# First node rows and edge tables in one block, the mixing branch spread over two edge layers

## The edit

The tables, the weights of the first layer and the first nodes' graph rows are made in one block, the nodes in lots of seven tiles. Keys, values and their products leave it. They are made inside the edge layers 0 and 1, four of the eight heads in each, in 49 units, one in every second group. The other weights, the centring of the key and value weights and the mixing branch's matrix come at the starts of the edge layers (the matrix at that of layer 2). The first indices of a layer are loaded in the block before it. The clearing of the sums of layer 0 moves into the first block.

```diff
+MIX_LAYERS = 2
+HALF = INNER // MIX_LAYERS
+HALF_HEADS = MH // MIX_LAYERS
+assert SLOTS * NT < NG - SLOTS
 EXPERTS = 8
...
+def edge_steps(eng, l, step, tail):
+
+    units = NT if l < MIX_LAYERS else 0
+    rounds = (NG - tail) // SLOTS
+    for n in range(SLOTS):
+        step(n, n, units > 0 and n == 0)
+    def loop(start, end, mixes):
+        with eng.Fori(start, end) as i:
+            for u in range(SLOTS):
+                step(i * SLOTS + u, u, mixes and u == 0)
+
+    if units:
+        loop(1, units - 1, True)
+        for u in range(SLOTS):
+            step((units - 1) * SLOTS + u, u, u == 0)
+    loop(max(units, 1), rounds, False)
+    for n in range(rounds * SLOTS, NG):
+        step(n, n % SLOTS, False)
+
+
...
+def prologue(nc, T, x, src_t, W, al, ar, dst_last, dst_groups):
...
+                def stats(n):
+                    dve.wait_ge(x_in[n % S], 16 * (n // S + 1))
+                    for t in range(G):
+                        s = dve.bn_stats(st[:, t, :], xs[:, n % S, t, :])
+                    s.then_inc(stat, 1)
+                    dve.wait_ge(stat, 2 * n + 1)
+                    for t in range(G):
+                        s = dve.bn_aggr(mv[:, n * G + t, :], st[:, t, :])
+                    s.then_inc(stat, 1)
+                    dve.wait_ge(stat, 2 * n + 2)
+                    dve.tensor_scalar(sd[:, n * G:(n + 1) * G].unsqueeze(2), mv[:, n * G:(n + 1) * G, 1:2], EPS, None,
+                                      ALU.add).then_inc(var_ready, 1)
+
+                def inverse(n):
+                    one = slice(n * G, (n + 1) * G)
+                    dve.wait_ge(rooted, n + 1)
+                    link(dve.reciprocal(inv[:, one], inv[:, one]))
+                    dve.scalar_tensor_tensor(shift[:, one], mv[:, one, 0], -1.0, inv[:, one], ALU.mult, ALU.mult
+                                             ).then_inc(inv_ready, 1)
+
+                dve.wait_ge(w_loaded, 48)
+                weight_rows(dve, link, T, 0, w_in, a_in, prod)
+                done["weights"] = count[0]
+                stats(0)
+
                 dve.wait_ge(loaded, 16)
                 link(dve.tensor_scalar(last[:, :], last[:, :], 7, None, ALU.arith_shift_right))
...
+                stats(1)
+                inverse(1)
+                stats(2)
+                stats(3)
+                inverse(2)
                 dve.wait_ge(gathered, CH * 16)
...
+                dve.wait_ge(er_out, CHUNKS)
+                split_er(dve, T, tmp[:, :, :], T.split, 0)
...
+                for n in range(CHUNKS):
+                    at = slice(n * G * P, (n + 1) * G * P)
+                    pool.wait_ge(xt_out, LOTS * (n + 1))
+                    pool.dma_start(T.xt_d[at, :].rearrange("(t p) f -> p t f", p=P), xt[:, n % 2, :, :]
+                                   ).then_inc(xt_stored[n % 2], 16)
+                    pool.wait_ge(row_out, G * (n + 1))
+                    pool.dma_start(T.rows_d[0][at, :].rearrange("(t p) r -> p t r", p=P), rows[:, n % 2, :, 0:ROW]
+                                   ).then_inc(row_stored[n % 2], 16)
+                    pool.tensor_copy(T.er[:, n * G:(n + 1) * G, :], rows[:, n % 2, :, ROW:EXT]).then_inc(er_out, 1)
+                    if n == 1:
+                        pool.memset(T.acc[:, :], 0.0).then_inc(T.acc_cleared, 1)
+                for u in range(2):
+                    pool.wait_ge(xt_stored[u], 16 * slot_total(CHUNKS, u, 2))
...
+                for n in range(S):
+                    load(n)
+                root(0)
+                norm(0)
+                for n in range(CHUNKS):
+                    if n + 1 < CHUNKS:
+                        root(n + 1)
+                    for k in range(LOTS):
+                        copy_xt(n, k)
+                        if k > 0:
+                            copy_rows(n, k - 1)
+                        elif n > 0:
+                            copy_rows(n - 1, LOTS - 1)
+                        if k == 1 and n + 1 < CHUNKS:
+                            norm(n + 1)
+                        if n == CHUNKS - 2:
+                            copy_locs(k)
+                    if n + S < CHUNKS:
+                        load(n + S)
+                copy_rows(CHUNKS - 1, LOTS - 1)
...
+                for i in range(IDX):
+                    sp.dma_start(T.idx[:, i, :], src_t[:, i * SET:(i + 1) * SET]).then_inc(T.idx_in[i % 3], 16)
...
+            def variances(n):
+
+                m = unit(n)
+                need(dve, S.kv_squared, m + 1)
+                dve.tensor_reduce(S.var[:, :].unsqueeze(2), S.kv[:, :].rearrange("p (h d) -> p h d", d=MD), AX.X,
+                                  ALU.add).then_inc(S.kv_summed, 1)
+                need(dve, S.kv_summed, m + 1)
+                dve.tensor_scalar(S.var[:, :], S.var[:, :], 1.0 / MD, EPS, ALU.mult, ALU.add).then_inc(S.var_ready, 1)
+
+            def scale_values(n):
+
+                m = unit(n)
+                need(dve, S.kv_rooted, m + 1)
+                dve.reciprocal(S.dev[:, :], S.dev[:, :]).then_inc(S.dev_ready, 1)
+                need(dve, S.dev_ready, m + 1)
+                dve.tensor_tensor(S.wt[:, :], S.dev[:, 0:HALF_HEADS], S.dev[:, HALF_HEADS:2 * HALF_HEADS], ALU.mult
+                                  ).then_inc(S.wt_ready, 1)
+                need(dve, S.wt_ready, m + 1)
+                dve.tensor_tensor(S.kv[:, HALF:2 * HALF].rearrange("p (h d) -> p h d", d=MD),
+                                  S.kv_ps[:, HALF:2 * HALF].rearrange("p (h d) -> p h d", d=MD),
+                                  S.wt[:, :].unsqueeze(2).to_broadcast([P, HALF_HEADS, MD]), ALU.mult
+                                  ).then_inc(S.values_ready, 1)
+
+            def add_dots(n):
+
+                m = unit(n)
+                need(dve, S.dots_done, m + 1)
+                one = dots[:, l * HALF:(l + 1) * HALF]
+                dve.tensor_tensor(one, one, S.kv_ps[:, 0:HALF], ALU.add).then_inc(S.dots_added, 1)
+
...
+            def logits(n, u, mixes=False):
...
+                if mixes:
+                    add_dots(n - 2)
                 need(dve, S.arrived, LOTS_ALL * l + last + 1)
...
+            def step(n, u, mixes=False):
                 has = lambda k: not isinstance(n, int) or 0 <= n + k < NG
                 nxt, nxt2 = (u + 1) % GS, (u + 2) % GS
+                if mixes:
+                    variances(n)
...
+                if mixes:
+                    scale_values(n)
...
+            dve.wait_ge(T.acc_cleared, l + 1)
             if l == 0:
                 dve.memset(S.ends, NEG).then_inc(S.carried, 1)
                 dve.wait_ge(S.carried, 1)
+                clear()
+            dve.wait_ge(S.early_in, early_in)
+            if l == 0:
+                late_weights()
+            if l < MIX_LAYERS:
+                centre()
+            else:
+                mix_matrix()
+            S.early_links.append(links[0])
             one_hot_t(0, 0)
             logits(0, 0)
             step(-1, GS - 1)
-            steps(dve, NG, GS, step, tail=2)
+            edge_steps(dve, l, step, tail=2)
             dve.wait_ge(S.added, GV * (N0 + NG))
 
...
+            def mix(n):
+
+                m = unit(n)
+                i = uses(n, 0, SLOTS)
+                need(act, S.kv_done, m + 1)
+                nc.scalar.activation(S.kv[:, :], S.kv_ps[:, :], ACT.Square).then_inc(S.kv_squared, 1)
+                if not isinstance(n, int) or i + 1 < NT:
+                    act.dma_start(S.xt[:, :], T.xt_d[bass.ds(i * P + P, P), :]).then_inc(S.xt_in, 16)
+                need(act, S.kv_summed, m + 1)
+                nc.scalar.activation(S.kv[:, 0:HALF], S.kv_ps[:, 0:HALF], ACT.Copy).then_inc(S.keys_ready, 1)
+                need(act, S.var_ready, m + 1)
+                nc.scalar.activation(S.dev[:, :], S.var[:, :], ACT.Sqrt).then_inc(S.kv_rooted, 1)
+                nc.scalar.activation(S.nothing[:, :], T.one[:, :], ACT.Exp).then_inc(T.passed, 1)
+
...
+            def step(n, u, mixes=False):
                 nxt = (u + 1) % GS
                 if not isinstance(n, int) or n + 1 < NG:
                     one_hot(n + 1, nxt, 0)
                     one_hot(n + 1, nxt, 1)
+                if mixes:
+                    mix(n)
+                if not isinstance(n, int) or n + 1 < NG:
+                    rescale(n + 1, nxt)
                     weights_of(n + 1, nxt)
-                    rescale(n + 1, nxt)
                     one_hot(n + 1, nxt, 2)
                     one_hot(n + 1, nxt, 3)
 
+            early_loads()
             step(-1, GS - 1)
-            steps(act, NG, GS, step, tail=GS)
+            edge_steps(act, l, step, tail=GS)
 
...
+            def keys_values(n):
+
+                m = unit(n)
+                need(pe, S.xt_in, 16 * (m + 1))
+                need(pe, S.centred, FC * (l + 1))
+                need(pe, S.dots_added, m)
+                pe.sem_inc(T.passed, 1)
+                for c in range(FC):
```

(171 more changed lines are left out.)

494 lines of the change are left out of this document (165 added, 329 removed).

## The program it belongs to

```python
xn = _layernorm(x)                       # x: (6250, 256)
h = x_l @ W[l]                           # three graph layers, 8 heads of 32
e = leaky_relu((h . al)[src] + (h . ar)[dst], 0.2)
m = segment_max(e, dst)
ex = exp(e - m[dst])
out = segment_sum(h[src] * ex / segment_sum(ex, dst)[dst], dst) + b
...
q, k, v = split(xn @ Wqkv.T)             # mixing branch, 8 heads of 64
k, v = _inst_norm_lastdim(k), _inst_norm_lastdim(v)
dots = einsum('bhnd,bhne->bhde', k, v)   # summed over all 6250 nodes
mix = (einsum('bhnd,bhde->bhne', q, dots) / n) @ Wout.T + bout
x = x + graph(xn) + mix
x = x + moe(_layernorm(x))               # 8 experts, top 2
```

## Baseline

| | |
|---|---|
| time, median of 3 runs | 7585.36 us (7583.81 to 7586.41) |
| time of the profiled execution | 7586.06 us |
| its span | 7584.5 us |
| POOL (GpSimd) busy | 5023.7 us, 66% |
| DVE (VectorE) busy | 4810.0 us, 63% |
| PE (TensorE) busy | 4805.0 us, 63% |
| ACT (ScalarE) busy | 3206.8 us, 42% |
| DMA, mean over the span | 137 GB/s |
| granted TensorE clock, mean | 0.788 of full |

### One profiled run, no edit

The page is one execution under the profiler, slowest core; times in us unless marked ns, Lnnn a source line. Parts: engine busy times, 40 slices in busy tenths (PEclk is TensorE's granted clock), DMA queues, the critical chain, the costliest instruction groups (busy, mean ns, idle before and its releaser), DMA issues. The chain is left out here.

```text
span 7584.5 us, 125425 instructions
## 1 busy us (share of the span) xinstructions
PE 4805.0 (63%) x22426; PEld 3458.0 (46%) x22427; DVE 4810.0 (63%) x11726; ACT 3206.8 (42%) x8684; POOL 5023.7 (66%) x5187
## 2 busy tenths in 40 slices
PE   4946666666666666666666666566666666667765
PEld 2534444444444444444444444444444444444455
DVE  5746666666666566666666666566666666665434
ACT  2434444444444344444444444444444444442122
POOL 1167777777777377777777776577777777773343
PEclk9977878887788787787778787777777877776578
DMA  2145555555555355555555554444444444444235
GB/s 71 67 123 151 156 150 149 154 152 152 149 154 152 103 153 152 151 155 152 149 153 152 152 155 119 124 136 140 136 136 137 139 137 135 137 140 120 71 103 181
DMA packets 584998, 1042.19 MB, mean 137 GB/s; under 512 B 199866, under 2 KB 374438, under 8 KB 584618
## 3 DMA queue, kind: packets, MB, share of 16 engines
q0 software_dynamic: 247808, 697.34, 34.2%
q1 hardware_dynamic: 330574, 336.19, 14.7%
q10 hardware_dynamic: 6364, 6.40, 0.2%
HBM read 916.66 MB, written 122.68 MB: 137 GB/s over the span
## 5 line engine op out<-in xcount | busy, mean ns | idle before, releaser
L691 POOL DMA_INDIRECT g_rows<-rows_d,idx x4848 | 4726.8, 975 | 1564.9 <-issue 1424.4
L995 PE MATMUL sum_ps<-weighted,hot 128*128 128x264 f32 x10848 | 3447.7, 465 | 10.7 <-DVE weighted L836 3.7
L995 PEld LDWEIGHTS sum_ps<-weighted,hot 128*128 128x128 f32 x10848 | 2355.2, 232 | 463.4 <-issue 73.5
L907 ACT ACTIVATE square<-row,neg_loc 128x128 f32<-128x128 f32 x5424 | 1737.0, 391 | 175.7 <-PEq L593 26.8
L836 DVE TENSOR_TENSOR weighted<-g_rows,ex_ps 128x1024 f32<-128x1024 f32 x1356 | 1620.3, 1216 | 177.2 <-ACT ex_ps L923 177.2
L958 PE MATMUL turn_ps<-ident,e 128*128 128x128 f32 x339 | 154.5, 456 | 2172.3 <-DVE e L770 2172.3
L923 ACT ACTIVATE ex_ps<-below_m 128x128 f32<-128x128 f32 x339 | 95.3, 281 | 3167.0 <-DVE below_m L827 3167.0
L958 PEld LDWEIGHTS turn_ps<-ident,e 128*128 128x128 f32 x339 | 61.1, 180 | 2307.8 <-issue 1210.0
L910 ACT ACTIVATE hot<-square,one 128x512 f32<-128x512 f32 x1356 | 978.8, 722 | 153.9
L764 DVE TENSOR_TENSOR pre<-g_rows,er_ps 128x32 f32<-128x32 f32 x1356 | 215.7, 208 | 1023.2 <-POOLq L675 793.6
L854 DVE TENSOR_TENSOR acc<-acc,sum_ps 128x264 f32 x1356 | 575.2, 424 | 290.3 <-issue 281.2
(11 more groups left out here) (263 smaller groups left out, 5105.0 us busy)
## 6 DMA issues: line engine op xcount, KB each, us to landing
loc_row<-loc_d SPq DMA_DIRECT2D x339, 512.0 KB
g_rows<-rows_d,idx POOLq DMA_INDIRECT x4848
slots_d<-blank SPq DMA_DIRECT2D x226, 258.0 KB
flags<-flag_d SPq DMA_DIRECT2D x2712, 8.1 KB
x_slots<-slots_d SPq DMA_DIRECT2D x56, 258.0 KB, 2.8
rows_d<-g_rows SPq DMA_DIRECT2D x14, 924.0 KB, 4.2
c_y<-homes_d SPq DMA_DIRECT2D x14, 896.0 KB, 11.8
chains<-chain_d SPq DMA_DIRECT2D x678, 0.5 KB
```

The lines of the kernel that those rows point to most:

```text
L691: pool.indirect_dma_start(S.rows[:, at, :], None, T.rows_d[l], bass.IndirectOffsetOnAxis(ap=S.idx[:, u, k * LOT + j:k * LOT + j + 1].bitca ...
L907: nc.scalar.activation(S.square[:, j, :], T.row[:, :], ACT.Square, bias=at).then_inc(S.squared, 1)
L995: i = nc.tensor.matmul(S.sum_ps[v % SUMS][:, 0:ROW], S.hot[:, u, t, :], S.weighted[:, u, t, :], start=(t % BT == 0), stop=(t % BT == BT - 1))
```

## On the chip

Run time went down by 4.0%.

The changed kernel takes 7282.31 us (median of 4 runs, 7275.39 to 7293.63) against 7584.59 us before (median of 4): the ratio is 0.9604, with a 95% interval from 0.9587 to 0.962. The forecast was 7297 us.

What follows compares the result with a forecast made beforehand. The prediction took preparation to bound the kernel until the first gather, then GpSimd's 4848 gathers at about 1.30 us each. It summed 7585 - 314 (first gather) - 14 (indices) + 40 (units) = 7297 us, between 7250 and 7370.

Steps and rivals of the forecast that it cites:

- 186 us of units: Edge layers 0 and 1: 98 units at about 1.9 us of VectorE each, 186 us of work at most.
- 529 us of VectorE's waiting for gathers: Edge layers 0 and 1: two thirds of VectorE's 793.6 us of waits for gathers, set against the units' work.
- The first gather was forecast at 120 us: First block: preparation shrinks, so the first gather comes at about 120 us instead of 433.68, 314 us earlier.
- VectorE's 34 us of waiting for DMAs: First block, before the tables' last VectorE step at 73.87: about 34 us of DMA waits, filled by the rows' statistics.
- The units were forecast to cost 40 us: Edge layers 0 and 1: where groups bring few new tiles VectorE is later and units cost, 40 us added.
- The indices loaded ahead: Starts of the two later layers: each is spared about 7 us of waiting, 14 us in all.
- The sum: Whole kernel: 7585 - 314 - 14 + 40 = 7297 us.
- The strongest way to the other side: Edge loop: each unit's chain stretches it 3.5 us unabsorbed, 343 us, ending at 7600 us; slower was given 0.03.

## Afterwards

### Why the prediction was right

**The main cause.** The kernel is 302 us faster because work left the stretch before the first gather, where nothing hid it, for a loop that is paced by another engine's 4848 gathers. The first gather came at 136.41 us and not at 433.68, which is 297.3 of the 310.8 us between the two profiled executions. With the mixing branch alone taken out of the kernel before, the first gather came at 252.16 us and the kernel took 7400.77 us: 181.5 us of the 297.3 are the branch, the other 115.8 the merged block with lots of seven tiles and the work that was put off, which no run separates.

**That the branch costs nothing where it went** is shown by leaving its 98 units out of the changed kernel: 7296.75 us, no faster than the 7282.31 us with them. In the loop GpSimd issues a gather about every 1.29 us, with or without units (978 and 980 ns busy, and 0.30 us between two).

**That the gathers set the pace** is shown by gathering only three of four tiles: layer 2, which has no units, then took 1917.4 us and not 2091.7, and GpSimd waited for VectorE.

**What hides the units is two things.** The prediction set 186 us of units against 529 us of VectorE's waiting for gathers, and said in passing that a part would fall into waits for TensorE. The shares were the other way round. The 98 units are 207 us of VectorE's work. VectorE's three waits for TensorE in each group of tiles come to 537.5 us without the units and to 409.5 with them: 128.0 us, or 1.3 us a unit, lie there. The idle time before the logits, where VectorE waits for gathers, comes to 1021.0 us without and 946.7 with them (145.6 of it now stands before the adding of the products): 74.3 us, or 0.8 us a unit. The waits put down to gathers alone fell by more, from 800.7 to 636.5 us, but a part of that is only counted at another row.

With three of four tiles gathered the waits for TensorE still took 120.4 us of the units and the idle time before the logits only 14.2, and the same units cost 46.7 us (6865.58 against 6818.87 us), 0.48 us each. So the gathers' pace hides the smaller part of a unit, and a kernel with quicker gathers would pay for that part. An estimate of the whole room that the pace gives follows from the same run: without units a layer took 1913 us with three of four gathers, against 2092 with all, so about 180 us a layer, or somewhat more, as VectorE still waited for some gathers.

**The first gather was forecast at 120 us, 16 too early.** The block's work was sized well: TensorE was busy for 71.0 and ScalarE for 61.2 us in it, where the prediction said 65 each. It put the block's new waits at nothing. It let the rows' statistics fill VectorE's 34 us of waiting for DMAs, but the statistics wait for a DMA themselves. In the changed kernel VectorE waited 15.46 and 11.41 us for x, because the load of a lot is issued only when the lot three before it is done, and it lost 10.75 us in one operation that ran beside GpSimd's clearing of the sums (11.98 us where its like took 1.23). With the clearing at the start of the block the first gather came at 129.65 us, and with a fourth buffer for x as well at 118.61 us and the kernel took 7264.95 us.

**The units were forecast to cost 40 us, and cost nothing that can be measured.** The step that failed is the one that said that VectorE is the later engine where groups bring few new tiles, and that units cost there. GpSimd's waits for a slot that VectorE frees were 51.6 us before, 54.5 with the units and 62.1 without them: VectorE is the later one now and then, but the units did not add to these waits. That the ring of 48 tiles evens the groups out is a likely reason; no run tests it.

**The indices loaded ahead** were forecast at 14 us. The two passes between the layers became 8.0 and 9.8 us shorter, 17.8 in all, with 4.3 us at the end beside it that nothing here explains.

**The sum was closer than its terms.** In the profiled executions the first gather gave 16.4 us less than forecast and the passes 3.8 more, the end gave 4.3 that were not forecast, and the layers grew by 8.5 us, within their scatter, and not by 40. The errors in front and in the loop went opposite ways; that they left 15 us against the median is in part luck.

**The strongest way to the other side**, that the chain TensorE, ScalarE, VectorE, ScalarE with two table loads stretches the loop by 3.5 us a unit, did not happen. ScalarE is busy with a unit for 0.58 + 0.38 + 1.28 + 0.21 + 1.28 + 0.20 = 3.9 us. But the square is made before VectorE needs it (done at 693.44, used at 693.87 us), and the unit's last operation on ScalarE ended at 698.01, 3.57 us before the weights' exponent began; in all 98 units of the trace that distance is between 3.07 and 3.76 us. VectorE's wait for the exponent's result was 169.1 us with the units and 169.3 without.

The Trainium skill ("ScalarE: Activation LUTs", section "What ACT_TABLE_LOAD costs") gives 1283 ns for a load and a drain of 1380 ns with it, 2.66 us for every switch. The trace agrees with the load and shows no drain here: in all 98 units the square root begins within 0.02 us of the end of its load, and the next load within 0.02 us of the end of the square root. As an estimate from the page's figure, two drains would have held ScalarE 2.8 us longer in each unit, about as long as the 2.50 us of idle time that was left in the unit above.

### What to carry to other kernels

Where one engine's issue rate paces a long loop, the waits of the other engines are room for work that stands alone elsewhere: sum the waits of the engine that would do the work, not its busy share. Sum two kinds apart, those for the engine that sets the pace (793.6 us here) and those inside the engine's own chain (540.6 us for TensorE before the change), for 207 us of units. The second kind took the larger part here, and stayed room when the pace changed. And compare idle time over all the rows that a change can move it between, since the releaser of one row alone misleads. Spread the work in small units, put each piece where the engine waits anyway, and fetch its inputs a unit ahead. Then look at what the block that it left is bound by now: here it was loads issued too late and one clearing beside VectorE's work, 17 us for two small edits.

### What the runs showed of the hardware

A GpSimd memset stops some VectorE operations for as long as it runs. A tensor_scalar of 128x2048 f32 began 0.01 us before the rows show the memset and took 11.98 us beside its 10.89; with the memset elsewhere it took 1.23. With the memset at the block's start, a copy of 128x256 that began 6.8 us into it took 4.24 us instead of 0.29 and ended 0.15 us after it; with the fourth buffer as well it took 4.46 us and ended 0.16 us after. The Trainium skill ("SBUF — State Buffer", section "Who interferes with whom") says that VectorE's copies and tensor_scalars in the modes that use two ports and GpSimd's instructions lock each other out of a shared pair of ports for a whole instruction, the one that comes first keeping it. The traces agree with the lock's length and, for the copy, with the order: the memset had begun 6.8 us earlier. Whether GpSimd did come first at 63.27 us can't be told from two rows that lie 0.01 us apart.

TensorE's granted clock was higher where the units ran. Windows of 1500 us inside layer 0, of the kernel before, the changed kernel and that without units, in this order (length, busy of PE, PEld, DVE, ACT and POOL, granted clock, DMA share, GB/s):

```profile
500.00:2000.00 1500.00, 952.85 (x4573) 688.16 (x4573) 999.80 (x2438) 691.40 (x1876) 1129.13 (x1162) 0.79 0.56 152
```

```profile
500.00:2000.00 1500.00, 1033.45 (x4892) 731.52 (x4892) 1073.54 (x2680) 855.26 (x2122) 1133.08 (x1162) 0.83 0.57 156
```

```profile
500.00:2000.00 1500.00, 957.15 (x4540) 691.17 (x4541) 996.01 (x2432) 694.65 (x1864) 1134.24 (x1158) 0.77 0.54 151
```

With TensorE busy for 1033 us of the 1500 the mean was 0.83 of full speed, with 953 and 957 us 0.79 and 0.77: a mean over its two levels, 1.2 and 2.4 GHz. The higher clock gave nothing to the time that can be seen here: layer 0 took 2083.5, 2085.8 and 2094.7 us in the three.
